# The FFN's first product in seven block products for the last two token tiles, with W1's operand sums kept in DRAM

## The chip, the cores and the metric

The kernel runs on all 8 cores of one Trainium2 chip (trn2). The eight sequences of the batch are spread over them, one to a core, and no core needs anything from another. The metric is the device time of the slowest core in microseconds. A difference under 2% is called no change.

## The reference

Two layers act on x of shape (8, 2048, 1024). What matters here is the end of the second one, a dense mixture of 8 experts, in which every expert is computed for every token:

```python
x = x + attn0(layernorm(x)) + ffn0(layernorm(x))
xn = layernorm(x)
x = x + gated_linear_attention(xn) + ffn1(xn)

# ffn1: N tokens, D = 1024, H = 2048, E = 8 experts
h = gelu(einsum('nd,edh->neh', xf, w1) + b1)
y = einsum('neh,ehd->ned', h, w2) + b2
out = (y * norm_g[:, None, None]).sum(axis=1)
```

## The kernel before

The FFN is cut into 4 token tiles of 512 tokens and, for each tile, 32 **chunks** of 512 hidden columns (all experts in a row), 128 chunks in all, numbered c = 0 to 127. In a chunk, TensorE makes four **a units** (`("a", n)`, the first product h = x W1 of 128 hidden columns each, 24 matmuls of 512 columns) and seven **p units** (`("p", n)`, the second product h W2). Both factors are split into a bf16 high and low part, so each product is three bf16 matmuls: high by high, high by low, low by high.

The second product is already done in seven block products: a 2 by 2 block product is made from seven products of sums of blocks (instead of eight), and the results are added up into 2 by 2 output blocks. For it, sums of the four gelu blocks are made by VectorE in `HF` (`h_adds`), cast by ScalarE to `HCH` and completed by VectorE to `HCL` (`h_low`). The sums of W2's blocks are made once by GpSimd in 256 **prep tasks**: the SP queue loads blocks into `PIN` (`prep_load`), GpSimd adds them in `PT`, ScalarE casts the high parts to `PO` (`act_prep`), GpSimd subtracts to get the low parts, and SP stores 448 KB to the DRAM scratch `w2c` (`prep_store`). From there each p unit loads 512 KB into a ring of three, `W2R` (`w2_load`).

W1 has no such store: for every chunk, SP loads four blocks in f32 to `STG` (`stage_load`), ScalarE casts them to `W1H` and VectorE subtracts to `W1L` (`act_split`, `dve_split`). The layer-normed x of a token tile lies in `XH`, `XL`, which are loaded at chunks 32, 64 and 96 (the **turns**, where the p units go first and the a units last, `TURN`).

The order of units in a chunk is a list written out by hand (`ORDER`, `TURN`), and all engines walk through the same list, each with its own waits. At eight places of each chunk (`POINTS`, a **point**) every engine also does one step of side work: in chunks 0 to 8 the rest of the second layernorm (`pe_side`, first loop), from then to chunk 105 the gated linear attention (8 groups of 96 points, 12 chunks, each; weights come in slabs of 256 KB, `SLAB`), and on GpSimd, ScalarE and SP one prep task. With one task to a point the 256 tasks end in chunk 31. Units use four PSUM banks in turn (`bank_free`): a unit can start once the unit four places ahead of it has been read out, an a unit by ScalarE's gelu, half a p unit by VectorE's addition to `ACC` (`y_add`).

Of the kernel before, what the change touches and what calls it, by code (L numbers as in the profile page):

```python
# [5 lines left out]
F32 = mybir.dt.float32  # L6
# [15 lines left out]
NC = 128  # L22
# [38 lines left out]
def split_units(c, ev):  # L61

    if c + 1 >= NC:
        return ()
# [4 lines left out]

def cast_pair(c, ev):  # L70

    if c >= NC:
        return None
    return ({("a", 1): 0, ("a", 3): 1} if turns(c) else {("p", 0): 0, ("p", 4): 1}).get(ev)
# [42 lines left out]
def build_program():  # L117
# [21 lines left out]
    xl_d = scr("xl_s", [NCH * 128, 1024], BF16)  # L139
    w2c_d = scr("w2c_s", [32 * 7 * 128, 2048], BF16)  # L140
# [7 lines left out]
    def pack(start, *specs):  # L148
# [24 lines left out]

    HME, CWB, CWX, VTIL = pack(FB + 8 * KB, ("HME", [128, 512], F32, 4), ("CWB", [128, 512], F32, 4),
# [17 lines left out]
    (XNF, BUF1, BUF2, V, OB, SLAB, QBD, ATS, HS, KTL, TH, ZS) = pack(  # L192
# [3 lines left out]
        ("KTL", [128, 512], F32, 4), ("TH", [128, 1024], F32, 4),  # L196
        ("ZS", [64, 256], F32, 4))
    OGF, = pack(XB + 16 * KB, ("OGF", [128, 2048], F32, 4))
# [56 lines left out]
    p_add, p_hi, p_lo = sem("p_add"), sem("p_hi"), sem("p_lo")  # L255

# [8 lines left out]

    def prep_load(e, m):
        cp, p, h = m // 8, m % 8 // 4, m % 4
        if m >= 3:
            e.wait_ge(p_lo, m - 2)
        for b, place0 in ((0, 2), (1, 0)):  # L270
            e.dma_start(out=view(PIN, (m % 3) * 512 + place0 * 128, [[128, 2], [1, 128]]),
                        in_=bass.AP(w2_d.tensor, (4 * cp + 2 * p + b) * 131072 + h * 128,
                                    [[1024, 128], [512, 2], [1, 128]])).then_inc(pf_in[m % 3], 16)

    def prep_store(e, m):
        cp, p, h = m // 8, m % 8 // 4, m % 4
# [24 lines left out]
    def bank_free(t, kind, k, n, q=0):  # L301
# [4 lines left out]
        if pk == "a":  # L306
# [30 lines left out]
    with nc.Block() as blk:  # L337
# [3 lines left out]
        def _(e):  # L341
# [79 lines left out]
            def ln1_stores(s):  # L421
                if s % LSLOT == 4 and s < 12 * LSLOT:
# [7 lines left out]
                    e.dma_start(out=xh_d[rows, :], in_=SH[:, p * 1024:(p + 1) * 1024]).then_inc(st_out[p], 16)  # L430
# [1002 lines left out]
```

## Time and profile before

| | us |
|---|---|
| time before, median of 3 runs (lowest, highest) | 6573.7 (6555.2, 7734.2) |
| time of the profiled execution | 6561.8 |
| its span on the slowest core (core 5) | 6560.2 |
| span of the fastest core | 6510.2 |
| PE busy in the span | 6390.1 (97%) |

The profiled execution is the one that the rows below come from. Its time is 1.6 us more than its span, and 12 us less than the median. The trace is that of core 5. A timeline row gives the start, the length, the engine, the line, the tiles and the shape; a matmul's own length contains its way through the array, so what a stream of matmuls costs is read from start to start.

### The profile page before, as it was taken

Reading aid. Unit: us, or ns where it says so; the run is one execution under the profiler, and the core shown is the slowest. Engines: PE = TensorE matmul, PEld = TensorE weight load, DVE = VectorE, ACT = ScalarE, POOL = GpSimd, SP = SyncE. Lnnn points to the kernel's source line nnn. Section 1 sums busy time; section 2 is a strip of 40 time slices with the busy share of each in tenths; the row PEclk is TensorE's granted clock in tenths of the full one; section 3 lists DMA queues with packets and bytes.
Section 4 is the critical chain, followed back from the end, with each engine's and each line's share of the span. In section 5 each row is a group of like instructions: output and inputs, shape, how many; then the busy total and the mean of one; then the engine's idle time right before and its main releaser. Section 6 shows DMA issues by size and latency. Waiting matters only on the chain.

```text
span 6560.2 us, 84290 instructions; the slowest of 8 cores (6510.2 to 6560.2 us)
## 1 busy us (share of the span) xinstructions
PE 6390.1 (97%) x27888; PEld 3063.7 (47%) x27888; DVE 3433.5 (52%) x4849; ACT 1783.8 (27%) x2121; POOL 1168.2 (18%) x1542
## 2 busy tenths in 40 slices
PE   8789999999999999999999999999999999999999
PEld 5234445444445444544444454445444444444444
DVE  4567656554645454454445544544454554555555
ACT  2433343333322221222122222222221222222221
POOL 4355677777630000000000000000000000000000
PEclk8799999999999999999999999999999999999999
DMA  5388888888874444434443544444344444444444
GB/s 160 109 237 240 258 256 245 264 261 257 239 232 167 141 147 158 148 132 161 150 151 133 188 149 143 138 167 144 133 157 154 161 152 157 146 146 151 151 151 145
DMA packets 676213, 1145.17 MB, mean 175 GB/s; under 512 B 45704, under 2 KB 406792, under 8 KB 675792
## 3 DMA queue, kind: packets, MB, share of 16 engines
q1 hardware_dynamic: 675792, 1139.79, 54.5%
q8 instruction: 236, 3.87, 0.2%
q14 instruction: 185, 1.52, 0.1%
HBM read 982.32 MB, written 157.29 MB: 174 GB/s over the span
## 4 chain that ended last, share of the span: by engine, by line
PE 86%; DMA 4%; DVE 3%; issue 1%; POOL 1%; DVEq 1%; ACT 1%; POOLq 1%; SPq 1%; ACTq 0%
PE ps L835 12%; PE ps L837 12%; PE ps L836 12%; PE ps L851 10%; PE ps L852 10%; PE ps L853 10%; PE ps L692 9%; PE ps L682 3%; DMA PIN<-w 2%; DMA W2R<-w2c_s 1%; PE ps L698 1%; PE ps L707 1%; POOL PO L524 1%; POOLq L538 1%; PE ps L613 1%
## 5 line engine op out<-in xcount | busy, mean ns | idle before, releaser
L1374 DVE TENSOR_TENSOR ACC<-ps,ACC 128x512 f32<-128x512 f32 x1736 | 1173.8, 690 | 1412.3 <-PE ps L853 1381.1
L835 PE MATMUL ps<-XH,W1H 128*128 128x512 bf16 x4096 | 1558.0, 380 | 39.8 <-DVE ACC L1374 33.9
L836 PE MATMUL ps<-XL,W1H 128*128 128x512 bf16 x4096 | 1557.8, 380 | 0.0
L837 PE MATMUL ps<-XH,W1L 128*128 128x512 bf16 x4096 | 1557.4, 380 | 0.0
L851 PE MATMUL ps<-W2R,HCH 128*128 128x512 bf16 x3584 | 1365.1, 381 | 50.9 <-DMA W2R<-w2c_s 49.4
L852 PE MATMUL ps<-W2R,HCH 128*128 128x512 bf16 x3584 | 1364.8, 381 | 0.0
L853 PE MATMUL ps<-W2R,HCL 128*128 128x512 bf16 x3584 | 1364.2, 381 | 0.0
L1023 ACT ACTIVATE HF<-ps,B1S 128x512 f32<-128x512 f32 x512 | 352.6, 689 | 3672.7 <-PE ps L837 3650.7
L1349 DVE TENSOR_TENSOR HF<-HF 128x256 f32<-128x256 f32 x256 | 114.9, 449 | 1198.7 <-ACT HF L1023 1198.7
L1080 DVE TENSOR_TENSOR W1L<-STG,W1H 128x1024 bf16<-128x1024 f32 x512 | 660.6, 1291 | 7.5 <-ACT W1H L862 7.5
L835 PEld LDWEIGHTS ps<-XH,W1H 128*128 128x128 bf16 x4096 | 402.8, 98 | 549.0 <-issue 105.4
L836 PEld LDWEIGHTS ps<-XL,W1H 128*128 128x128 bf16 x4096 | 401.8, 98 | 525.3 <-issue 74.7
L837 PEld LDWEIGHTS ps<-XH,W1L 128*128 128x128 bf16 x4096 | 401.8, 98 | 486.9 <-issue 6.3
L1360 DVE TENSOR_TENSOR HCL<-HF,HCH 128x1792 bf16<-128x1792 f32 x256 | 528.0, 2062 | 110.4 <-ACT HCH L1031 96.8
L851 PEld LDWEIGHTS ps<-W2R,HCH 128*128 128x128 bf16 x3584 | 353.6, 99 | 495.8 <-issue 117.2
L852 PEld LDWEIGHTS ps<-W2R,HCH 128*128 128x128 bf16 x3584 | 351.9, 98 | 455.9 <-issue 68.8
L853 PEld LDWEIGHTS ps<-W2R,HCL 128*128 128x128 bf16 x3584 | 352.0, 98 | 427.3 <-issue 7.7
L1031 ACT ACTIVATE HCH<-HF 128x1792 bf16<-128x1792 f32 x256 | 434.3, 1696 | 409.1 <-DVE HF L1354 402.9
L862 ACT ACTIVATE W1H<-STG 128x1024 bf16<-128x1024 f32 x512 | 535.1, 1046 | 13.2 <-DMA STG<-w 13.2
L692 PE MATMUL ps<-SLAB,XNF 128*128 128x512 f32 x1024 | 481.2, 592 | 0.0
L524 POOL TENSOR_TENSOR PO<-PT,PO 128x512 bf16<-128x512 f32 x256 | 350.4, 1369 | 0.0
L524 POOL TENSOR_TENSOR PO<-PIN,PO 128x384 bf16<-128x384 f32 x256 | 262.1, 1024 | 208.6 <-ACT PO L873 208.4
(153 smaller groups left out, 4040.3 us busy)
## 6 DMA issues: line engine op xcount, KB each, us to landing
W2R<-w2c_s SPq DMA_DIRECT2D x896, 512.0 KB, 4.8
STG<-w SPq DMA_DIRECT2D x512, 512.0 KB, 4.3
w2c_s<-PO SPq DMA_DIRECT2D x256, 448.0 KB, 5.8
PIN<-w SPq DMA_DIRECT2D x512, 128.0 KB, 5.3
SLAB<-wv SPq DMA_DIRECT2D x128, 256.0 KB, 4.7
SLAB<-wg SPq DMA_DIRECT2D x128, 256.0 KB, 4.7
SLAB<-wo SPq DMA_DIRECT2D x128, 256.0 KB, 4.4
SLAB<-wq SPq DMA_DIRECT2D x64, 256.0 KB, 4.7
```

The costliest lines, as they stand in the source:

```text
L524: op = q.tensor_tensor(view(PO, o + 128, [[256, n], [1, 128]]), src.rearrange("p (a b) -> p a b", b=128), view(PO, o, [[256, n], [1, 128]] ...
L692: mm = t.matmul(bank(b0 + ch), src[:, ch * 1024 + dc * 128: ch * 1024 + dc * 128 + 128], SLAB[:, (idx % 4) * 512:(idx % 4) * 512 + 512], s ...
L835: t.matmul(hb, W1H[:, wc: wc + 128], xh, start=(dc == 0), stop=False)
L836: t.matmul(hb, W1H[:, wc: wc + 128], xl, start=False, stop=False)
L837: mm = t.matmul(hb, W1L[:, wc: wc + 128], xh, start=False, stop=(dc == 7))
L851: t.matmul(yb, HCH[:, hcol: hcol + 128], wh, start=(p == 0), stop=False)
L852: t.matmul(yb, HCH[:, hcol: hcol + 128], wl, start=False, stop=False)
L853: mm = t.matmul(yb, HCL[:, hcol: hcol + 128], wh, start=False, stop=(p == 1))
L862: s.activation(W1H[:, u * 1024:(u + 1) * 1024], STG[:, (n % 2) * 1024:(n % 2 + 1) * 1024], AF.Copy).then_inc(w_hi, 1)
L1080: v.tensor_tensor(W1L[:, u * 1024:(u + 1) * 1024], STG[:, (n % 2) * 1024:(n % 2 + 1) * 1024], W1H[:, u * 1024:(u + 1) * 1024], ALU.subtrac ...
L1360: v.tensor_tensor(HCL[:, hcol: hcol + 1792], HF[:, 0:1792], HCH[:, hcol: hcol + 1792], ALU.subtract).then_inc(h_lo, 1)
L1374: op = v.tensor_tensor(ya, yb, ya, ALU.add)
```

## The change

For chunks 64 to 127 (`SEVEN` = 64, the last two token tiles) the first product too is made from seven block products. An a unit (now seven to a chunk) is 24 matmuls of 256 columns, each with its own weight load of 128 columns, so 168 matmuls instead of 96 make a chunk's first product. The sums of x's blocks (`XO`, 3.5 MB a tile in place of the 2 MB of `XH`, `XL`) and of W1's blocks (`w1c`, 512 KB to an a unit) are made by GpSimd in 272 more prep tasks, in the second token tile, and kept in DRAM. In the last two tiles the a units load them to a ring of three, `W1R` (`w1_load`); the casts and subtractions of W1 (`act_split`, `dve_split`) go there. ScalarE copies the first product of a chunk to `G0`, VectorE merges the other six into `G0`, `G1`, `G2` in seven additions (`merge`), and the gelus are eight of 256 columns instead of four of 512. The order of units and points in these chunks is `ORDER7`, `TURN7`, `POINTS7`. In chunks 3 to 8, the high and low parts of x of the last two tiles are no longer made and stored.

```diff
+SEVEN = 64
+PROD1 = ((1, 2), (0, 0), (4, 4), (5, 5), (2, 6), (3, 3), (6, 1))
+ORDER7 = (("a", 0), ("p", 5), ("a", 1), ("p", 6), ("a", 2), ("p", 0), ("a", 3), ("p", 1), ("a", 4), ("p", 2),
+          ("a", 5), ("p", 3), ("a", 6), ("p", 4))
...
+    NTASK = 528
...
+            def w1_load(ar):
+                if not 0 <= ar < 7 * (NC - SEVEN):
+                    return
+                cp, i = (ar // 7) % 32, ar % 7
+                if ar < 3:
+                    e.wait_ge(h_mm, 4 * SEVEN)
+                else:
+                    e.wait_ge(f_mm, ar - 2)
...
+                k = cp * 7 + PROD1[i][1]
+                e.dma_start(out=W1R[:, (ar % 3) * 2048:(ar % 3 + 1) * 2048],
+                            in_=w1c_d[k * 128:(k + 1) * 128, :]).then_inc(w1r_in[ar % 3], 16)
...
-            for m in range(256):
+            for m in range(NTASK):
...
+                        bank_free(t, "a", c, n)
+                        for d in range(4):
+                            xc = PROD1[n][0] * 2048 + d * 512
+                            xh, xl = view(XO, xc, [[256, 2], [1, 128]]), view(XO, xc + 128, [[256, 2], [1, 128]])
+                            for u in range(2):
+                                wc = (ar % 3) * 2048 + u * 1024 + d * 256
+                                hb = view(ps, fbank("a", c, n) * 512 + u * 256, [[128, 2], [1, 128]])
+                                t.matmul(hb, W1R[:, wc: wc + 128], xh, start=(d == 0 and u == 0), stop=False)
+                                t.matmul(hb, W1R[:, wc: wc + 128], xl, start=False, stop=False)
+                                mm = t.matmul(hb, W1R[:, wc + 128: wc + 256], xh, start=False,
+                                              stop=(d == 3 and u == 1))
+                        mm.then_inc(f_mm, 1)
...
+            def merge(c, n):
+                if n == 0:
+                    return
+                k = c - SEVEN
+                v.wait_ge(f_mm, 7 * k + n + 1)
...
+                pb = bank(fbank("a", c, n))
+                for to, of in ((), ((G1, G0),), ((G0, G0),), ((G2, G0),), ((G1, G2),), ((G2, G2), (G0, G0)),
+                               ((G0, G0),))[n]:
+                    op = v.tensor_tensor(to[:], pb, of[:], ALU.add)
+                op.then_inc(f_add, 1)
```

What moves is seen on two engines. First VectorE in a chunk late in the kernel, with no side work. The HF rows are `h_adds`, ACC is `y_add`, HCL is `h_low`, W1L the split of W1. Before:

```order
L1349 TENSOR_TENSOR HF<-HF 128x256
L1350 TENSOR_TENSOR HF<-HF 128x256
L1352 TENSOR_TENSOR HF<-HF 128x256
L1354 TENSOR_TENSOR HF<-HF 128x256
L1374 TENSOR_TENSOR ACC<-ps,ACC 128x512 x2
L1360 TENSOR_TENSOR HCL<-HF,HCH 128x1792
L1374 TENSOR_TENSOR ACC<-ps,ACC 128x512 x2
L1080 TENSOR_TENSOR W1L<-STG,W1H 128x1024
L1374 TENSOR_TENSOR ACC<-ps,ACC 128x512 x4
```

The same place after the change, from the end of a chunk into the next (G_70, G_71 and G_103 are `G0`, `G1` and `G2`, and L1565 is `merge`):

```order
L1520 TENSOR_TENSOR HF<-HF 128x256
L1540 TENSOR_TENSOR ACC<-ps,ACC 128x512 x2
L1526 TENSOR_TENSOR HCL<-HF,HCH 128x1792
L1540 TENSOR_TENSOR ACC<-ps,ACC 128x512 x2
L1565 TENSOR_TENSOR G_71<-ps,G_70 128x512
L1540 TENSOR_TENSOR ACC<-ps,ACC 128x512 x2
L1565 TENSOR_TENSOR G_70<-ps,G_70 128x512
L1540 TENSOR_TENSOR ACC<-ps,ACC 128x512 x2
```

The four splits of a chunk are gone, and seven additions out of PSUM stand between the additions to ACC.

Second the SP queue around the turn at chunk 64. Before:

```order
L444 DMA W2R_62<-w2c_s 128x2048 x2
L360 DMA STG_57<-w1 128x1024
L489 DMA XH_53<-xh_s 128x4x1024
L489 DMA XL_54<-xl_s 128x4x1024
L444 DMA W2R_62<-w2c_s 128x2048
```

After:

```order
L519 DMA W2R_62<-w2c_s 128x2048
L587 DMA XO_68<-xo_s 128x7168 x2
L551 DMA W1R_69<-w1c_s 128x2048 x2
L478 DMA SLAB_98<-wg1 128x512
L349 DMA w1c_s<-PO_65 128x7x256
L336 DMA PIN_63<-w1 128x2x128 x2
L519 DMA W2R_62<-w2c_s 128x2048
```

Between two loads of W2R there now stand the two halves of XO, two loads of W1R, a slab and a prep task's store and loads; the load of W1's block to STG, which stood ahead of XH, is gone.

## Rows read from the trace of the kernel before

**Rows 1.** The page: busy time of PE; GpSimd and DRAM traffic in 40 slices.

```profile
PE 6390.1 (97%) x27888; PEld 3063.7 (47%) x27888; DVE 3433.5 (52%) x4849; ACT 1783.8 (27%) x2121; POOL 1168.2 (18%) x1542
POOL 4355677777630000000000000000000000000000
GB/s 160 109 237 240 258 256 245 264 261 257 239 232 167 141 147 158 148 132 161 150 151 133 188 149 143 138 167 144 133 157 154 161 152 157 146 146 151 151 151 145
```

**Rows 2.** The page: the chain that ended last, by line.

```profile
PE ps L835 12%; PE ps L837 12%; PE ps L836 12%; PE ps L851 10%; PE ps L852 10%; PE ps L853 10%; PE ps L692 9%; PE ps L682 3%; DMA PIN<-w 2%; DMA W2R<-w2c_s 1%; PE ps L698 1%; PE ps L707 1%; POOL PO L524 1%; POOLq L538 1%; PE ps L613 1%
```

**Rows 3.** Groups by form, whole span: first and second product, and a weight load.

```profile
L835 PE MATMUL ps<-XH,W1H 128*128 128x512 bf16 x4096 | 1558.0, 380 | 39.8 <-DVE ACC L1374 33.9 <-DVE XL L1188 4.9 <-DVE ACC L1380 1.0
L851 PE MATMUL ps<-W2R,HCH 128*128 128x512 bf16 x3584 | 1365.1, 381 | 50.9 <-DMA W2R<-w2c_s 49.4 <-DVE ACC L1374 1.1 <-issue 0.2
L835 PEld LDWEIGHTS ps<-XH,W1H 128*128 128x128 bf16 x4096 | 402.8, 98 | 549.0 <-issue 105.4
```

**Rows 4.** Timeline of PE at three places; and line 806's weight loads.

```profile
2459.52 0.38 PE L835 MATMUL ps<-XH,W1H 128*128 128x512 bf16 x1
2459.73 0.38 PE L836 MATMUL ps<-XL,W1H 128*128 128x512 bf16 x1
...
1212.10 1.04 PE L806 MATMUL ps<-EYE,OB 128*128 128x128 f32 x8
...
L806 PEld LDWEIGHTS ps<-EYE,OB x128: 137/140/143, 1211.9 to 5498.3; 128*128 128x128 f32 x128
```

**Rows 5.** Window without side work, line 835 alone.

```profile
5709.00:6097.00 388.00, 120.90 (x319) 31.31 (x320) 1.00 0.44 149
```

**Rows 6.** Line 953, once a group of 12 chunks: groups 0 to 1 and 2 to 3.

```profile
L953 ACT ACTIVATE ZS<-ps,SM x2: 452/454/455, 755.8 to 1376.0; 64x256 f32<-64x256 f32 x2
...
L953 ACT ACTIVATE ZS<-ps,SM x2: 469/470/470, 1996.5 to 2602.2; 64x256 f32<-64x256 f32 x2
```

**Rows 7.** Waits of PE: total, times, longest; 756 to 1376, then 2602 to 3208.

```profile
PE ps L835 <- DVE ACC L1374: 6.1, 1, 6.1
PE ps L851 <- DMA W2R<-w2c_s: 3.4, 1, 3.4
...
PE ps L835 <- DVE ACC L1374: 0.3, 1, 0.3
```

**Rows 8.** Timelines of VectorE and PE at 1459, of VectorE at 2687.

```profile
1458.73 6.16 DVE L1266 TENSOR_TENSOR_SCAN BUF<-SEG,BUF 128x128 f32<-128x128 f32 x8
...
1469.89 0.58 PE L835 MATMUL ps<-XH,W1H 128*128 128x512 bf16 x1 [5.60 <-DVE ACC L1374]
...
2686.82 2.62 DVE L1266 TENSOR_TENSOR_SCAN BUF<-SEG,BUF 128x128 f32<-128x128 f32 x8
```

**Rows 9.** Turns: PE's waits from 3500 to 5300; SP queue; a window at chunk 96.

```profile
PE ps L851 <- DMA W2R<-w2c_s: 11.8, 2, 7.8
...
5168.96 0.38 SPq L489 DMA_DIRECT2D XH<-xh_s  x1
...
5175.00:5180.00 5.00, 0.94 (x4) 0.23 (x3) 0.87 (x2) 0.00 (x0) 0.00 (x0) 0.94 1.05 408
```

**Rows 10.** Windows: PE, PEld, DVE, ACT, POOL busy, clock, DMA share, GB/s.

```profile
1000.00:1400.00 400.00, 396.45 (x1730) 190.21 (x1729) 223.92 (x284) 147.09 (x215) 285.62 (x375) 1.00 0.88 256
...
5800.00:6200.00 400.00, 400.00 (x1855) 181.32 (x1853) 219.51 (x290) 103.68 (x104) 0.00 (x0) 1.00 0.43 149
```

**Rows 11.** Groups by form, 2300 to 2900 for VectorE, whole span for ScalarE.

```profile
L1374 DVE TENSOR_TENSOR ACC<-ps,ACC 128x512 f32<-128x512 f32 x168 | 114.4, 690 | 166.5 <-PE ps L853 164.3
L1080 DVE TENSOR_TENSOR W1L<-STG,W1H 128x1024 bf16<-128x1024 f32 x48 | 58.4, 1216 | 0.0
...
L1023 ACT ACTIVATE HF<-ps,B1S 128x512 f32<-128x512 f32 x512 | 352.6, 689 | 3672.7 <-PE ps L837 3650.7
```

**Rows 12.** Waits of PE from 480 to 800 us.

```profile
PE ps L851 <- DMA W2R<-w2c_s: 14.0, 8, 3.7
PE ps L835 <- DVE ACC L1374: 10.0, 5, 5.3
```

More of the change, by code:

```diff
@@ L51, in order, with is_point @@
 def order(c):
-    return TURN if turns(c) else ORDER
+    if c < SEVEN:
+        return TURN if turns(c) else ORDER
+    return TURN7 if turns(c) else ORDER7
+def is_point(c, ev):
+    return ev in (POINTS if c < SEVEN else POINTS7)
 def chunk_of(c, kind, n):
@@ L67, in split_units, with sum_pair @@
     return {("p", 6): (0,), ("p", 1): (1,), ("p", 3): (2,), ("p", 4): (3,)}.get(ev, ())
+def sum_pair(c, ev):
+    if c >= NC:
+        return None
+    if c < SEVEN:
+        return {("a", 1): 0, ("a", 3): 1}.get(ev)
+    return ({("a", 5): 0, ("a", 6): 1} if turns(c) else {("p", 2): 0, ("p", 4): 1}).get(ev)
 def cast_pair(c, ev):
@@ L73, in cast_pair, with low_pair, gelus_before @@
         return None
-    return ({("a", 1): 0, ("a", 3): 1} if turns(c) else {("p", 0): 0, ("p", 4): 1}).get(ev)
+    if c < SEVEN:
+        return ({("a", 1): 0, ("a", 3): 1} if turns(c) else {("p", 0): 0, ("p", 4): 1}).get(ev)
+    return sum_pair(c, ev)
+def low_pair(c, ev):
+    if c < SEVEN or c >= NC:
+        return cast_pair(c, ev)
+    return ({("a", 5): 0, ("a", 6): 1} if turns(c) else {("a", 5): 0, ("p", 4): 1}).get(ev)
+def gelus_before(c):
+    return 4 * c if c <= SEVEN else 4 * SEVEN + 8 * (c - SEVEN)
 def prep_core_inputs(inputs, c):
@@ L491, in _ @@
                                         ).then_inc(xhl_in, 16)
-                    if c % 32 == 0 and c and x == 10:
+                    if c % 32 == 0 and c and x == len(order(c)) - 1:
                         tt = c // 32 - 1
@@ L1016, in _ @@
                 for kind, n in order(c):
-                    if kind == "a" and c < NC:
+                    if c >= SEVEN and c < NC:
+                        act_seven(s, c, (kind, n))
+                    elif kind == "a" and c < NC:
                         hp = 2 * c + n // 2
@@ L1403, in _ @@
                     k = chunk_of(c, kind, n)
+                    p = sum_pair(c, (kind, n))
+                    if kind == "a" and c >= SEVEN and k is not None:
+                        merge(c, n)
+                    if p is not None:
+                        h_adds(2 * c + p)
                     if kind == "p" and k is not None:
```

190 lines of the change are left out of this document (144 added, 46 removed).

## Prediction

> **What bounds the kernel now.** I read the page's busy line and slices first: PE is busy 97% of the span, GpSimd works only in the first 13 of 40 slices, and DRAM traffic is near 250 GB/s while it does and near 150 afterwards [rows 1]. The chain of work that ended last then says that the kernel is one stream of matmuls: lines 835 to 837 (first product) hold 36% of it, lines 851 to 853 (second product) 30%, the attention's matmuls most of the rest [rows 2]. The groups show that PE hardly ever stands still before the two products: 40 us before line 835, 51 before line 851, in the whole span [rows 3]. So an edit counts by what it takes from PE's stream, and by the waits that it puts into it. A matmul's record (380 ns) is no price, as it contains the way through the array; the timeline gives 0.21 to 0.22 us from start to start for 512 bf16 columns [rows 4]. The window without side work has 319 matmuls of line 835, at 32 a chunk 9.97 chunks, in 388.0 us, so 38.9 us a chunk; divided by its 96 + 84 matmuls that is 216 ns each, with no gap left over [rows 5].
>
> **The matmuls taken away.** A chunk's first product goes from 96 matmuls of 512 columns to 168 of 256. The nearest row for the new form is the eight transposes of line 806. The group spans 1.04 us from first start to last end; with 0.27 us for the last one's own length that is 0.77 us for seven steps, 110 ns each [rows 4]. They are f32 with 128 columns, which this trace runs at the pace of 256 bf16 columns (half of 216 is 108), and each has its own weight load. So 168 x 109.5 ns = 18.4 us against 96 x 216 ns = 20.7 us: 2.35 us less a chunk, and over 64 chunks **-150 us**. The weight loads are the doubt, since there are 72 more and each must fit under a shorter matmul. A bf16 load's record is 98 ns [rows 3], just under the spacing; the loads of line 806 last 140 ns and still stand 110 ns apart [rows 4], so loads overlap and a record is not what one occupies. I take 109.5 ns. The lower bound is 108 (-166 us), the upper 113 ns (-111 us).
>
> **The prep tasks in the second tile.** GpSimd, idle after chunk 31, now works on to chunk 65, and SP, ScalarE and the DMA engines with it. That is not on PE's path in itself, but the first tile shows its price. Line 953 runs once in each attention group. From group 0 to 1, with prep tasks at every point, 620.2 us pass; from group 2 to 3, without, 605.7 [rows 6]. So a group of 12 chunks costs 14.5 us more with prep tasks. Of this, two waits are seen: PE waits 6.1 us for VectorE and 3.4 us for a load of W2R, where the quiet group has 0.3 us [rows 7]. The first is the scan of line 1266: beside GpSimd its eight instructions take 6.16 us, without it 2.62, and PE's next a unit then finds its bank unread [rows 8]. After such a wait PE's first matmuls come at the half clock (0.58 us long instead of 0.38 [rows 8]), which is part of the rest. The change puts two whole groups (2 and 3) and the first two thirds of group 4, with its scan, beside prep tasks, and the turn at chunk 32 too: 2 x 14.5 + 9 = **+38 us**. At least the three scans remain (+18); if group 4 and the turn each cost a full one and more, it is +60. Traffic is what the first tile had, 256 GB/s at 0.88 of the DMA engines' time [rows 10], since tasks, slabs and both weight streams are the same in kind.
>
> **The last two tiles beside PE.** VectorE loses four splits of 1.22 us a chunk and gains seven merges out of PSUM, for which an addition of the same shape costs 0.69 us [rows 11]: 4.9 against 4.8 us, so its load stays near 22 us of a chunk that becomes 36.5 us. ScalarE loses four casts and gains one copy and the overhead of four more gelus, of which one of 512 columns lasts 0.69 us [rows 11]; it is idle most of the time. What is new is that an a unit's bank is now freed by VectorE. Every bank must be read within the next three units, which in the new order always last 1.3 + 1.3 + 2.6 = 5.2 us; before it was as little as 3 x 1.3 = 3.9 us after a p half. The place to watch is again the scan with the table loads around it, which without GpSimd is just met (0.3 us [rows 7]). Following its instructions through the new order, with the scan next to the chunk's last merge and sums, I get one or two us late, in the three groups left: **+5 us** (0 to +20). DMA: a chunk without side work moves 14 x 0.52 = 7.3 MB in 36.5 us, 201 GB/s. That is over the 150 of before and under the 256 that the first tile sustains [rows 10], and each ring load is issued five units ahead of its use, some 13 us. I cost it at nothing; what hides it is that lead.
>
> **The turns.** Before, PE waited twice for W2R at the turns at 64 and 96, 7.8 us and 4.0 (11.8 together) [rows 9], because a load for the fourth p unit stands behind 2 MB of XH and XL. Now it stands behind 3.7 MB of XO (at 64 also behind 1.0 MB of W1R and a prep task). At the 408 GB/s that such a moment reaches [rows 9], 1.6 MB more are 4 us, at 64 some 8 us. Against it, XH was itself late: before the turn the queue waited for a split of W1 to free STG, and that load and its wait are gone from the last two tiles, which gives about 4 us back each time. Net **0** at 96 and a few us at 64, which I put at **+2 us** together (-10 to +15).
>
> **The second layernorm.** Eight of its twelve blocks no longer make and store high and low parts: two fewer stores and one fewer wait of SP, a ScalarE copy and a VectorE subtraction (about 1.2 us) less in each. PE waits 14.0 us for W2R and 10.0 for VectorE in these chunks [rows 12]. A third of that is **-8 us** (-24 to 0).
>
> **Sum.** -150 + 38 + 5 + 2 - 8 = -113 us. On the profiled execution's 6561.8 us that is 6449 us; the median of before lies 12 us higher, and against it the forecast is 6461 us, a ratio of 0.983. Against the median the 2% that can be told from no change are 131 us, so the edge is 6442 us, and the sum stands 18 us short of it.
>
> **Rivals.** (1) *The prep tasks cost less, the rest gives more.* Only the scans' waits return (+18 instead of +38), and the layernorm gives half of its waits (-12): -150 + 18 + 5 + 2 - 12 = -137, so 6437 us, just beyond the edge. For it: of a group's 14.5 us only 9.5 are explained by waits. Against it: both first-tile groups last over 620 us, the one without any turn as well [rows 6]. 0.30. (2) *The weight loads set the pace of the 256-column matmuls.* This is the one that ends on the other side. If a step takes t ns, the first product costs 168 t against 20.7 us; with the other terms at +37 the change gains nothing at t = 120 ns and is 2% slower from t = 132 ns. At 113 ns the time is 6499 us, at 135 ns 6735. For it: 98 of 109 ns is a thin margin, and the trace has no bf16 matmul under 512 columns. Against it: the 140 ns loads at 110 ns spacing [rows 4]. 0.08, of which 0.04 slower by over 2%. The Trainium skill (TensorE: Matmul & The Clock Gate, the mechanism of row and column tiling) has a rule by which this would happen: weight loads overlap a running matmul only in a different row group, and these all use every row. By that rule a step would be the stream and the load in a row, some 205 ns, and the change a loss of hundreds of us; the same rule would have made the 512-column steps over 300 ns, and they are 216 [rows 5], so I give it no chance beyond rival 2's. (3) *VectorE's merges come too late in every chunk.* Seven additions that used to be ScalarE's business are now on PE's way to its banks; one us a chunk makes +64 us, 6525 us. For it: VectorE also waits for gelus and casts between them. Against it: its load is unchanged and the spacing of banks grows. 0.08, of which 0.01 slower.
>
> **How the numbers follow.** My forecast keeps 0.54. All low bounds together give -166 + 18 + 0 - 10 - 24 = -182, all high ones -111 + 60 + 20 + 15 + 0 = -16; they won't meet on one side. I take 6410 to 6535: it holds the forecast, rival 1, the 113 ns case and the one us a chunk, and leaves out the large losses of rival 2. Faster by over 2%: rival 1 and a small part of the forecast's own spread, 0.33. Slower: 0.05. Within 2%: 0.62.
>
> **What would show it.** In the profile after: matmuls of line 952 to 954 start 109 to 110 ns apart, and a late chunk lasts 36.5 us in place of 38.9; line 953's counterpart shows about 620 us from group 2 to 3, and the scan in groups 2 to 4 takes some 6 us; GpSimd is busy to about slice 22; PE's waits after chunk 66 sum to under 15 us, the turn at 96 among them at 2 to 5 us. It is wrong if the new matmuls stand wider, if PE waits for line 1565 in ordinary chunks, or if the second tile's groups stay near 606 us.

## The result and the profile after

The changed kernel takes 0.9955 of the time before (95% interval 0.9935 to 0.9975): within 2%, and a real gain of under 1%. By that ratio the gain is 29 us, and between the two profiled executions it is 42 (6519.66 us against 6561.77), where 113 were forecast. Of the eight executions of each kernel five of after and three of before ran with a lower clock on one die or both (median of all eight 6945.5 us after, 6564.4 before), so every comparison here uses undisturbed executions, or the cores of an undisturbed die. Of after these are 6518.3, 6519.3 and 6519.7 us; of before 6540 to 6574 us, with a median of 6548.

The page of after, the lines that answer to [rows 1] and [rows 2], and four groups that answer to [rows 3]:

```profile
PE 6252.2 (96%) x32496; PEld 3508.0 (54%) x32496; DVE 3568.6 (55%) x5033; ACT 1889.9 (29%) x2721; POOL 2422.6 (37%) x3174
POOL 5454567776766677767677400000000000000000
GB/s 172 139 248 217 226 243 248 265 256 254 245 263 254 256 237 266 246 257 239 258 250 240 249 220 184 168 203 190 188 170 209 196 206 190 194 203 202 202 202 192
DMA PIN<-w 10%; PE ps L983 8%; PE ps L984 8%; PE ps L985 8%; PE ps L807 6%; PE ps L952 6%; PE ps L954 6%; PE ps L953 6%; PE ps L967 3%; PE ps L968 3%; PE ps L969 3%; POOL PO L630 3%; PE ps L797 2%; POOLq L644 2%; SPq L336 2%
L983 PE MATMUL ps<-W2R,HCH 128*128 128x512 bf16 x3584 | 1375.1, 384 | 112.8 <-DMA W2R<-w2c_s 99.7
L952 PE MATMUL ps<-XO,W1R 128*128 128x256 bf16 x3584 | 977.6, 273 | 8.1 <-DMA W1R<-w1c_s 8.1
L967 PE MATMUL ps<-XH,W1H 128*128 128x512 bf16 x2048 | 790.8, 386 | 52.8 <-DVE ACC L1540 47.6
```

GpSimd now works through 23 slices. PE's wait for W2R before the second product doubled, from 49.4 us to 99.7. The old first product has half its matmuls left and still the larger wait for VectorE, 47.6 us against 33.9. So the loss sits in the first two tiles, where the new product is not used. This page is of core 3, whose granted clock was 0.81 for some 155 us about the start of group 0, and core 5, the one of the rows of before, had 0.78 to 0.81 in its first 240 us; so the 42 us between these two executions is rougher than the 29 of the ratio. The rows of after below are of core 4.

**The new product.** Timeline of PE in a late chunk, then two windows of core 4: line 952 alone over exactly ten chunks, and all engines (PE, PEld, DVE, ACT, POOL, clock, DMA share, GB/s).

```profile
5899.82 0.27 PE L953 MATMUL ps<-XO,W1R 128*128 128x256 bf16 x1
5899.93 0.27 PE L954 MATMUL ps<-XO,W1R 128*128 128x256 bf16 x1
...
5842.00:6206.00 364.00, 152.39 (x560) 54.66 (x559) 1.00 0.68 202
...
5800.00:6200.00 400.00, 400.00 (x2769) 270.70 (x2767) 233.98 (x341) 81.67 (x119) 0.00 (x0) 1.00 0.69 203
```

The steps stand 110 ns apart (mean over the whole span 109.3). Line 952 runs 56 times a chunk, so 560 are ten chunks in 364.0 us: 36.4 us a chunk in place of 38.9. PE is busy all of the 400 us at 202 GB/s. These are the forecast's numbers (109.5, 36.5, 201).

**The first two tiles.** Line 1086 runs once in each attention group, as line 953 did before [rows 6]; the two rows are groups 2 to 3 and the last two groups. Then PE's waits in the second tile (total, times, longest) and from 3750 us to the end.

```profile
L1086 ACT ACTIVATE ZS<-ps,SM x2: 454/454/454, 1982.5 to 2607.7; 64x256 f32<-64x256 f32 x2
...
L1086 ACT ACTIVATE ZS<-ps,SM x2: 469/469/469, 4444.3 to 5022.9; 64x256 f32<-64x256 f32 x2
```

```profile
PE ps L983 <- DMA W2R<-w2c_s: 52.6, 19, 13.8
PE ps L967 <- DVE ACC L1540: 17.4, 3, 6.3
PE ps L952 <- DMA W1R<-w1c_s: 7.6, 1, 7.6
...
PE ps L983 <- DVE ACC L1540: 5.6, 5, 1.4
PE ps L983 <- DMA W2R<-w2c_s: 4.6, 1, 4.6
PE ps L983 <- ACT G L1154: 1.0, 1, 1.0
```

Group 2 lasts 625.2 us on this core where the quiet one was 605.7 and 620 was forecast; the late group lasts 578.6. From 1850 to 3700 us (the second tile and the turn at chunk 64) PE waits 19 times for a load of W2R, once 13.8 us long (chunk 64), and three times for VectorE, up to 6.3 us. Past chunk 66 all waits together are 11.2 us, and the turn at 96 costs 4.6.

The scan of group 2, and the first matmuls after the wait that it makes, to be set beside [rows 8]:

```profile
2071.56 5.46 DVE L1431 TENSOR_TENSOR_SCAN BUF<-SEG,BUF 128x128 f32<-128x128 f32 x8
...
2081.95 0.59 PE L967 MATMUL ps<-XH,W1H 128*128 128x512 bf16 x1 [6.32 <-DVE ACC L1540]
2082.33 0.63 PE L968 MATMUL ps<-XL,W1H 128*128 128x512 bf16 x1
```

After standing 6.3 us PE starts its next matmuls up to 0.43 us apart instead of 0.216, at a granted clock of 0.50 (2082 to 2084.5 us). On this core 16 bf16 steps of group 2 and 30 of group 3 go by at that pace, 3 and 6 us beyond the waits themselves; in the quiet group 2 of before it is 2 steps.

**The whole by stages**, in us, worked out from that once-a-group line. Each figure is the median over the cores that were undisturbed in that stretch (mean granted clock over 0.965 in it, over 0.917 in the start, where PE often stands): the start of group 0 (layernorm and the rest ahead of it), the seven intervals between groups, and from the start of the last group to the end. Group 1 holds the turn at chunk 32, group 4 the turn at 64 and the first five chunks of the new form (worth 12 us). "Die" is the median span of an undisturbed die, over all executions on that chip, less that of the kernel before on the same chip; before's dies lie up to 25 us apart there, so it holds to a few us. The kernels other than before and after are those of the next section.

| kernel | start | g0 | g1 | g2 | g3 | g4 | g5 | g6 | rest | die |
|---|---|---|---|---|---|---|---|---|---|---|
| before | 717 | 617.2 | 618.4 | 605.7 | 605.7 | 615.8 | 605.7 | 605.7 | 1525.7 | 0 |
| after | 730 | 621.6 | 639.7 | 634.5 | 627.6 | 631.8 | 578.3 | 578.6 | 1444.7 | |
| e1_product_alone | 727.5 | 616.5 | 617.6 | 605.7 | 605.7 | 606.5 | 578.3 | 578.6 | 1444.0 | -138 |
| e2_prep_alone | 722 | 616 | 631.2 | 624.8 | 621.5 | 626.0 | 605.7 | 605.9 | 1526.2 | +58 |
| e3_prep_traffic | 719 | 615.2 | 629.9 | 615.0 | 607.1 | 617.5 | 605.7 | 605.9 | 1527.0 | +28 |
| e4_prep_gpsimd | 722 | 620.3 | 622.0 | 610.2 | 614.0 | 625.8 | 605.7 | 605.9 | 1524.8 | +27 |
| e5_after_again | 725.5 | 617.9 | 633.6 | 632.9 | 623.0 | 629.5 | 578.3 | 578.6 | 1446.4 | -53 |
| e6_hold_turn | 730.5 | 622.9 | 634.2 | 629.2 | 617.5 | 630.6 | 578.3 | 578.6 | 1445.2 | -60 |
| e7_hold_heavy | 727 | 619.2 | 627.6 | 610.0 | 607.2 | 629.5 | 581.7 | 578.6 | 1443.4 | -95 |
| e8_after_narrow | 730.5 | 617.3 | 629.1 | 612.7 | 609.5 | 622.8 | 578.3 | 578.6 | 1444.4 | -100 |
| e9_hold_scan | 728.5 | 621.2 | 633.5 | 620.5 | 617.5 | 649.9 | 578.3 | 578.6 | 1443.8 | -52 |
| e10_hold_transfers | 727.5 | 618.3 | 633.5 | 618.8 | 612.7 | 650.8 | 578.3 | 578.6 | 1444.8 | -62 |
| e11_pieces | 727.5 | 617 | 625.8 | 609.7 | 606.8 | 623.0 | 583.5 | 578.6 | 1442.3 | -110 |
| e12_ln_full | 726.5 | 620.6 | 634.6 | 629.3 | 620.1 | 631.5 | 578.3 | 578.6 | 1445.7 | -64 |
| e13_prep_again | 723 | 615.2 | 633.9 | 630.9 | 622.4 | 625.4 | 605.7 | 605.9 | 1526.8 | +67 |
| e14_after_third | 728 | 620.1 | 639.6 | 632.9 | 630.2 | 632.3 | 578.3 | 578.6 | 1445.0 | -39 |
| e15_best | 725 | 621.8 | 628.1 | 611.1 | 606.9 | 623.5 | 583.7 | 578.6 | 1442.3 | -99 |

Without side work every group repeats to 0.3 us; with prep tasks the same kernel differs by several us between chips (g2 of e2 and e13), so only kernels of one chip are compared to a few us: e1 to e4, e5 to e8, e9 to e12, e13 to e15.

### The profile page after: what moved, and what is told of

Same layout as the page of the kernel before. It is cut to its first block, busy times and chain, and to the rows that moved or that the text cites. A ratio compares the mean times of both kernels' runs of the same rounds, so it can differ in the third digit from the quotient of the medians.

```text
span 6518.1 us, 100910 instructions; the slowest of 8 cores (6470.9 to 6518.1 us)
## 1 busy us (share of the span) xinstructions
PE 6252.2 (96%) x32496; PEld 3508.0 (54%) x32496; DVE 3568.6 (55%) x5033; ACT 1889.9 (29%) x2721; POOL 2422.6 (37%) x3174
## 4 chain that ended last, share of the span: by engine, by line
PE 67%; DMA 12%; POOL 5%; POOLq 5%; SPq 3%; DVE 3%; issue 2%; ACT 1%; DVEq 1%; ACTq 0%
DMA PIN<-w 10%; PE ps L983 8%; PE ps L984 8%; PE ps L985 8%; PE ps L807 6%; PE ps L952 6%; PE ps L954 6%; PE ps L953 6%; PE ps L967 3%; PE ps L968 3%; PE ps L969 3%; POOL PO L630 3%; PE ps L797 2%; POOLq L644 2%; SPq L336 2%
## 5 line engine op out<-in xcount | busy, mean ns | idle before, releaser
L983 PE MATMUL ps<-W2R,HCH 128*128 128x512 bf16 x3584 | 1375.1, 384 | 112.8 <-DMA W2R<-w2c_s 99.7
L952 PE MATMUL ps<-XO,W1R 128*128 128x256 bf16 x3584 | 977.6, 273 | 8.1 <-DMA W1R<-w1c_s 8.1
L953 PE MATMUL ps<-XO,W1R 128*128 128x256 bf16 x3584 | 977.5, 273 | 0.0
L954 PE MATMUL ps<-XO,W1R 128*128 128x256 bf16 x3584 | 977.5, 273 | 0.0
L967 PE MATMUL ps<-XH,W1H 128*128 128x512 bf16 x2048 | 790.8, 386 | 52.8 <-DVE ACC L1540 47.6
L968 PE MATMUL ps<-XL,W1H 128*128 128x512 bf16 x2048 | 790.1, 386 | 0.0
L969 PE MATMUL ps<-XH,W1L 128*128 128x512 bf16 x2048 | 789.0, 385 | 0.0
L1149 ACT ACTIVATE HF<-G,B1S 128x256 f32<-128x256 f32 x512 | 231.9, 500 | 1756.7 <-DVE G L1565 1489.8
L1565 DVE TENSOR_TENSOR G<-ps,G 128x512 f32<-128x512 f32 x448 | 303.7, 690 | 776.6 <-PE ps L954 773.0
L630 POOL TENSOR_TENSOR PO<-PT,PO 128x512 bf16<-128x512 f32 x528 | 718.3, 1360 | 0.0
L630 POOL TENSOR_TENSOR PO<-PIN,PO 128x384 bf16<-128x384 f32 x528 | 549.1, 1040 | 234.5 <-ACT PO L1005 234.3
L653 POOL TENSOR_TENSOR PT<-PIN 128x128 f32<-128x128 f32 x512 | 292.7, 572 | 872.2 <-DMA PIN<-w 837.0
L1003 ACT ACTIVATE PO<-PIN 128x384 bf16<-128x384 f32 x528 | 273.7, 518 | 1020.1 <-DMA w1c_s<-PO 487.9
```

The source lines that it names most:

```text
L630: op = q.tensor_tensor(view(PO, o + 128, [[256, n], [1, 128]]), src.rearrange("p (a b) -> p a b", b=128), view(PO, o, [[256, n], [1, 128]] ...
L952: t.matmul(hb, W1R[:, wc: wc + 128], xh, start=(d == 0 and u == 0), stop=False)
L953: t.matmul(hb, W1R[:, wc: wc + 128], xl, start=False, stop=False)
L954: mm = t.matmul(hb, W1R[:, wc + 128: wc + 256], xh, start=False, stop=(d == 3 and u == 1))
L967: t.matmul(hb, W1H[:, wc: wc + 128], xh, start=(dc == 0), stop=False)
L968: t.matmul(hb, W1H[:, wc: wc + 128], xl, start=False, stop=False)
```

## The experiments

**One part alone.** e1_product_alone leaves W1's operand sums out; XO and the ring W1R are filled from another stored tensor of the same size, with the same loads.

```diff
-    NTASK = 528
+    NTASK = 256
-                            in_=w1c_d[k * 128:(k + 1) * 128, :]).then_inc(w1r_in[ar % 3], 16)
+                            in_=w2c_d[k * 128:(k + 1) * 128, :]).then_inc(w1r_in[ar % 3], 16)
```

> The changed kernel without the 272 new prep tasks: W1R and XO are loaded in the same sizes at the same places, but from W2's sums, so the first product of the last two tiles is computed from wrong operands. Theory 1 (the missing gain went to the prep tasks in the second tile, and the new product gives its full 150 us): 6405 to 6425 us on a span of before of 6560, groups 2 and 3 back at 606 us. Rival (the new product itself gives less than 150 us, or the last two tiles have new waits of their own): 6450 us or more, with groups 2 and 3 at 606 us all the same.

It gives -138 us (6397.8 us). A late group of 12 chunks gains 27.4 us, 2.28 a chunk, so 146 us over 64; the start gives back some 7 (727.5 against 719 to 722 in e2 to e4, on the same chip). The turn at 64 is nearly free, as g4 falls by 9.3 of the 12 us that its new chunks are worth. e2_prep_alone is the other half: the kernel before, with all 528 prep tasks of the changed one and the old product.

```diff
-    NTASK = 256
+    NTASK = 528
```

> The kernel before with the 272 prep tasks in the second tile, whose results nobody reads. Theory 1: 80 to 100 us slower than before, about 6650 us, groups 2 and 3 at 627 to 635 us. Rival (the tasks cost what the first tile showed, 12 to 15 us a group, as predicted): 35 to 45 us slower, 6600 us.

It gives +58 us (6595.4 us), half as much again as the forecast for it and between its two expectations. The parts sum to -80; the whole is -39 to -53 (e14, e5), so 27 to 41 us arise only when both are there, as far as figures from different chips can tell.

**GpSimd or the traffic.** e3_prep_traffic keeps every transfer, wait and instruction of e2, but from the second tile's tasks on GpSimd's operations are one column wide per block (W1's sums are not computed). e4_prep_gpsimd keeps GpSimd's work at full width on data that is not renewed, and leaves out these tasks' loads and stores.

```diff
+                w = 128 if m < 256 else 1
-                b21, b22, b11, b12 = (PIN[:, (m % 3) * 512 + k * 128:(m % 3) * 512 + (k + 1) * 128] for k in range(4))
+                b21, b22, b11, b12 = (PIN[:, (m % 3) * 512 + k * 128:(m % 3) * 512 + k * 128 + w] for k in range(4))
```

```diff
-                if m < NTASK:
+                if m < 256:
-                q.wait_ge(pf_in[m % 3], 32 * (m // 3 + 1))
+                if m < 256:
+                    q.wait_ge(pf_in[m % 3], 32 * (m // 3 + 1))
```

> As the prep alone, but GpSimd's additions in the second tile are one column wide, so loads, stores, casts and all waits stay and only GpSimd's time is gone (the sums, which nobody reads, are wrong). Theory A (the SP queue stands at a store until GpSimd is done, and W2R's loads stand behind it): nearly all of the cost goes, under 20 us over before. Theory B (the DMA engines are full, and each extra MB delays W2R): most of the 80 to 100 us stays, 50 us or more over before. The waits for the scan (5 to 6 us a group) go in both.

> As the prep alone, but with no loads and stores for the tasks of the second tile: GpSimd and ScalarE do their full work on what lies in the buffers (the sums, which nobody reads, are wrong), and the SP queue has nothing of it. Theories A and B: only the three scans beside GpSimd are left, 20 to 25 us over before, groups 2 and 3 at 613 to 615 us. Rival C (VectorE slowed by GpSimd is what PE waits for): 50 us or more over before.

+28 and +27 us. e3 lies 8 us above its theory A and far under B; e4 lies 2 above its 20 to 25, and C falls. Their sum is 55 against e2's 58. Windows over the same 570 us of group 2 (PE, PEld, DVE, ACT, POOL, clock, DMA share, GB/s), of before, e2, e3 and e4 in this order:

```profile
2010.00:2580.00 570.00, 569.66 (x2479) 275.53 (x2478) 276.96 (x385) 134.03 (x137) 0.00 (x0) 1.00 0.45 152
```

```profile
2010.00:2580.00 570.00, 559.92 (x2423) 269.48 (x2422) 309.59 (x375) 216.98 (x312) 407.41 (x529) 0.99 0.87 260
```

```profile
2010.00:2580.00 570.00, 567.83 (x2470) 274.10 (x2469) 274.90 (x381) 220.26 (x318) 135.06 (x543) 1.00 0.92 265
```

```profile
2010.00:2580.00 570.00, 564.08 (x2441) 271.24 (x2440) 314.19 (x379) 213.39 (x312) 417.70 (x534) 0.99 0.43 148
```

With the traffic alone (e3) the DMA engines are busy at 0.92 and PE loses 2 us of 570 on the core shown, the mildest; on the others that were undisturbed it is 3 to 8. In the median g2 is 9 us above a quiet group, g3 1, and g1 11 above before's. GpSimd's work alone (e4) makes VectorE 37 us busier with six instructions fewer, and g2 to g4 cost 5, 8 and 10 us. The theory in which a full DRAM path carries the whole price falls; each half has a share. The waits for W2R come for the most part only with both together: PE's waits from 1990 to 3300 us in e2, e3 and e4, and the SP queue's waits from 2010 to 2620 in e2 and e3.

```profile
PE ps L872 <- DMA W2R<-w2c_s: 12.0, 8, 3.7
PE ps L856 <- DVE ACC L1395: 11.1, 2, 5.7
```

```profile
PE ps L858 <- DVE ACC L1397: 4.7, 3, 2.2
```

```profile
PE ps L857 <- DVE ACC L1399: 17.7, 3, 5.9
```

```profile
SPq L300 <- POOL PO L545: 194.5, 81, 6.0
```

```profile
SPq L300 <- POOL PO L546: 30.3, 31, 3.8
```

SP stands 194.5 us in 610 at the store of a prep task, waiting for GpSimd to end it, and the ring loads of W2R are queued behind that store. With GpSimd quick it stands 30.3 us. PE's waits for W2R are 11.3 to 19.3 us over the eight cores of e2, 0 to 5.4 over the undisturbed ones of e3 (core 1, shown, has none) and 0 in e4. The three rows for VectorE are those of the scan: e4 and e3 have three scans in the window, e2 two, so one costs 5.9 us in e4, 5.6 in e2 and 1.6 in e3.

The traces show how the two halves meet. The median load of W2R lands 4.7 us after its issue in this window before, 6.3 us in e2 and 7.2 in e3, so the traffic makes each load slower. But in e3 few are late, as SP issues them in time. Each of the eight loads that PE waited for in e2 (core 1, 1990 to 3300 us) was issued less than 14 us after SP had stood 4 to 7 us at a store, and took 7 to 11 us to land. So slow loads (e3) or a working GpSimd (e4) leave the lead of five units nearly intact, and the two together use it up. No run keeps both at full size and takes the store out of the loads' queue, so how much of the price that place in the queue has is not shown.

e8_after_narrow does e3's edit to the changed kernel, e5_after_again is the changed kernel on that chip.

> The changed kernel once more, on the chip of the three that follow. Theory 1 (its second tile costs 60 us more than the prep tasks cost before, wherever it runs): slowest core 6510 to 6520 us, group 1 near 640, group 2 near 630, group 4 near 632 us. Rival (half of that was the chip of the first run): group 2 and 3 at 620 to 625 us as in the prep alone, 6490 us, with the excess only in group 4, which has the turn at chunk 64.

> The changed kernel with GpSimd's additions of the 272 new tasks one column wide (the first product of the last two tiles is computed from wrong operands); all traffic and waits stay. Theory 1 (what SP waits for is GpSimd's time): 60 us or more under the changed kernel, groups 2 and 3 at 606 to 613 us, the turn's waits halved. Rival (the traffic beside XO and W1R does it): under 30 us.

-53 and -100 us. e5, 6484.6 and 6489.7 us, has the time of its rival and, with g2 at 633, the group 2 of its theory 1, so neither is met. The narrow GpSimd gives back 47, between the two theories' numbers. g2 and g3 fall by 20 and 14, to 7 and 4 us above a quiet group. So in the whole kernel GpSimd's time carries about half of what the prep tasks cost; the scan and SP's queue are the two ways that the traces show.

**Where in a group.** A group's dear places are four points at the scan and nine beside the 1 MB transfers of the attention. A table now says which task a point takes, and held points take none; the tasks pushed back run after the old last one.

```diff
-        return PRE + G0SLOT // 8 * 5 + sp - G0SLOT
+        return task_of[sp]
+
+    def held(sp):
+        c, k = sp // 8, (sp - G0SLOT - LEAD) % GSLOT
+        return sp > 252 and (c in (32, 64) or k in (10, 11, 12, 13, 70, 71, 72, 73, 74, 88, 89, 90, 91))
```

That is e7_hold_heavy. e6_hold_turn holds chunk 64 alone (`return c == 64`), e9_hold_scan the four points at the scan, e10_hold_transfers the nine at the transfers.

> The changed kernel with no prep task at the eight points of chunk 64; all later tasks move eight points on. Theory 1 (at the turn XO and W1R queue behind and beside prep tasks, and SP, held at their stores, is late with W2R and W1R): group 4 falls by 12 to 18 us, PE's wait of 14 us for W2R there to 8 or less and the one of 8 us for W1R to nearly none. Rival (the 3.7 MB of XO alone are the wait): group 4 falls by less than 5 us.

> As the hold at the turn, and no prep task either in chunk 32, near the loads of XNF and x1 and the store of xa in each group (side points 70 to 74 and 88 to 91), nor just ahead of the scan (10 to 13); the tasks run on to chunk 80 instead. Theory 1: each group of the second tile loses about half of its excess over 606 us, group 1 falls to 625, group 2 and 3 to 615, and the whole is 35 to 50 us under the changed kernel. Rival (the DMA engines' load, not the moment, is what costs): the excess moves with the tasks into groups 4 and 5 and the whole gains under 20 us.

e6 missed its theory and fits its rival: the longest W2R wait of the turn only went from between 13.2 and 15.4 us (e5, cores 0 to 3) to between 10.8 and 11.6, and g4 did not fall (629.5 and 630.6), though the waits for W1R there did (6.5 to 9.6 us in e5, 0 to 5.1 here). e7 met its theory: -95 us against -53, g2 and g3 down by 23 and 16 to 610.0 and 607.2. Its PE waits from 1990 to 3300 us and the window of group 2:

```profile
PE ps L994 <- DMA W2R<-w2c_s: 4.4, 2, 4.2
PE ps L978 <- DVE ACC L1551: 3.4, 3, 1.4
...
2010.00:2580.00 570.00, 564.79 (x2442) 271.43 (x2440) 308.27 (x380) 205.29 (x290) 353.31 (x463) 0.99 0.85 246
```

GpSimd is still busy 353 us of 570 and the DMA engines 0.85, so 13 of 96 points carried most of the price of g2 and g3.

> The changed kernel with no prep task at the four points ahead of each group's scan (side points 10 to 13) from chunk 32 on, nothing else. Theory S (half of a second-tile group's excess is VectorE late behind a scan that GpSimd slows): groups 2 and 3 fall from 632 and 625 us to about 622 and 617, the wait of 6 us for VectorE goes. Theory H (the 1 MB transfers beside prep traffic, and SP held at the store, are most of it): they fall by under 8 us each.

> The changed kernel with no prep task near the 1 MB transfers of each group (side points 70 to 74 and 88 to 91) from chunk 32 on, nothing else. Theory H: groups 2 and 3 fall by 12 us or more each, to about 617 and 612, and only the wait for VectorE at the scan is left. Theory S: they fall by under 8 us.

In g2 and g3 the scan's points are worth 9 and 3 us and the transfers' 10 and 7, counted from e12 (described below), which has its tasks at every point on that chip; both held are worth 20 and 13 there (e11, the next one) and 23 and 16 in e7. So both places count, the transfers' at least as much, and their effects roughly add. The levels that S gave for e9 (622, 617) and H for e10 (617, 612) came within 2 us, but the falls are smaller than those theories said, as the groups stand at 629 and 620 in e12 and not at 632 and 625. As whole kernels e9 and e10 stand at -52 and -62, no better than e12's -64: g4 rises by 18 and 19. On core 4 PE waits 20 us for W1R there (3480 to 3900 us) where e12 has 9, beside tasks that now run past the turn at 64 (GpSimd ends at 3750 and 3868 us, in e12 at 3665), which these two do not hold. e7 holds that turn, pushes its tasks further and shows no such rise, nor does e6; that this is what the hold of chunk 64 does is argued, not shown alone.

**The turns.** e11_pieces is e7 with XO, XH and XL loaded in pieces of 0.5 and 0.25 MB, one per unit, instead of all in a row.

```diff
-                        for q in range(2):
-                            e.dma_start(out=XO[:, q * 7168:(q + 1) * 7168],
-                                        in_=xo_d[tt * 128:(tt + 1) * 128, q * 7168:(q + 1) * 7168]).then_inc(xo_in, 16)
+                        xo_piece(e, tt, 0)
+                    if turns(c) and c >= SEVEN and 1 <= x <= 6:
+                        xo_piece(e, c // 32 - 2, x)
```

> As the hold at the heavy points, and the loads of a turn are cut up: XO in seven pieces of 512 KB, XH and XL in eight of 256 KB, one behind each p unit's load of W2R, and the first two of W1R at the last two. Theory Q (a turn's wait is W2R behind 4.7 MB in one queue): the waits of PE at the turns of 64 and 96 go from 11 and 5 us to under 2, groups 1 and 4 lose 8 to 12 us each against the hold, and the whole is 20 us under it, 6400 to 6415 us on an undisturbed die. Rival (what the turn needs in bytes it waits for in any order): under 5 us.

What it is up against is seen in the SP queue at chunk 64, in e5 and then in e1, which has no prep tasks there; and PE's waits there, of e5, e1 and e11:

```profile
3586.07 0.44 SPq L519 DMA_DIRECT2D W2R<-w2c_s  x1
3586.71 1.72 SPq L587 DMA_DIRECT2D XO<-xo_s  x2
3588.62 1.11 SPq L551 DMA_DIRECT2D W1R<-w1c_s  x2
...
3590.51 0.37 SPq L349 DMA_DIRECT2D w1c_s<-PO  x1
3590.99 11.01 SPq L336 DMA_DIRECT2D PIN<-w  x2
3602.41 0.34 SPq L519 DMA_DIRECT2D W2R<-w2c_s  x1
```

```profile
3504.61 0.79 SPq L587 DMA_DIRECT2D XO<-w2c_s  x2
3505.59 0.84 SPq L551 DMA_DIRECT2D W1R<-w2c_s  x2
...
3507.02 0.38 SPq L519 DMA_DIRECT2D W2R<-w2c_s  x1
```

```profile
PE ps L983 <- DMA W2R<-w2c_s: 16.5, 3, 14.3
PE ps L952 <- DMA W1R<-w1c_s: 6.5, 1, 6.5
```

```profile
PE ps L983 <- DMA W2R<-w2c_s: 6.2, 1, 6.2
```

```profile
PE ps L969 <- DMA W1R<-w1c_s: 7.5, 2, 4.6
PE ps L969 <- DMA XO<-xo_s: 4.8, 1, 4.8
```

Behind 3.7 MB of XO and 1 MB of W1R the two loads of a prep task take 11.0 us in SP's queue, and the next load of W2R is issued 16 us after XO; without the task it is 2.4 us. But that hold is a small part of PE's wait, as e6, which has no task at this chunk, shows:

```profile
3567.36 0.81 SPq L598 DMA_DIRECT2D XO<-xo_s  x2
3571.22 0.62 SPq L530 DMA_DIRECT2D W2R<-w2c_s  x1
...
3588.53 0.58 PE L994 MATMUL ps<-W2R,HCH 128*128 128x512 bf16 x1 [10.84 <-DMA W2R<-w2c_s]
```

The load is issued 3.9 us after XO, 12 us sooner, and PE can use it only 17.3 us later, while the DMA engines move 275 to 425 GB/s, busy 0.94 to 1.00 of their time (3572 to 3592 us): it waits behind the bytes of XO and W1R. Taking the task away saves 3 us of 14. In pieces (e11, cores 2 to 7) the W2R wait at 64 shrinks to between 0 and 5.7 us, and at 96 it is gone (4.6 us in after), but at 64 waits of 7.4 to 11.7 us for W1R and 3.3 to 4.8 for XO stand in its place. g4 falls from 629.5 to 623, g1 by 2, and the kernel is 15 us further from before than e7, though on another chip. That is less than theory Q's 20 us, whose waits under 2 us were not met at 64, and more than its rival's 5.

**The layernorm.** e12_ln_full is the changed kernel, but with high and low parts made and stored for all blocks again.

```diff
-                    if ci < 8:
+                    if ci < 16:
-                    t.wait_ge(xl_rdy, min(ci - 1, 8))
-                    if ci >= 10:
-                        t.wait_ge(xnx_rdy, ci - 1)
+                    t.wait_ge(xl_rdy, ci - 1)
```

> The changed kernel with the high and low parts of x of all tokens still made and stored in chunks 3 to 8, as before. My prediction's term: 8 us slower at the first side point of group 0 than the changed kernel. Theory V (with the stores gone PE is early and waits for VectorE's layernorm instead, so the edit gains nothing): within 4 us, or even earlier, with more of PE's waits on W2R and fewer on VectorE.

The start of group 0 is at 726.5 us, against 727.5 to 728.5 in the three kernels on its chip without this edit. So leaving the stores out gained nothing, as theory V said, and it is not what moved the start from the 719 to 723 of the kernels with the old product either: that stays in e12, and its cause stays open. PE's waits from 450 to 760 us, of e5 and of e12:

```profile
PE ps L967 <- DVE ACC L1540: 25.3, 5, 6.4
...
PE ps L983 <- DMA W2R<-w2c_s: 4.3, 1, 4.3
```

```profile
PE ps L981 <- DMA W2R<-w2c_s: 17.2, 9, 3.1
PE ps L965 <- DVE ACC L1538: 12.9, 4, 4.7
```

With the stores left out W2R's waits are 12.9 us less and the waits for VectorE 12.4 us more: one wait took the other's place. The two are from different chips, but e10, on e12's chip, shows the same on cores 4 to 7: 2.5 to 3.4 us for W2R and 24.7 to 27.3 for VectorE, where e12 has 6.3 to 18.9 and 6.7 to 20.8.

**On one chip.** Was e2's +58 the chip, and how much does the changed kernel add to the prep tasks' price? e13_prep_again is e2, e14_after_third is the changed kernel, and e15_best is e11 with e12's layernorm.

> The kernel before with the 272 prep tasks, results unread, once more. Theory chip (groups differ by the chip they ran on): groups 2 and 3 within 3 us of those of the changed kernel beside it. Theory kernel (the changed kernel makes them dearer): 621 to 624 us here against 628 or more beside it.

> The changed kernel, for the third time, on the chip of the run above and with its runs of before. Slowest core of an undisturbed execution 6485 to 6520 us; groups as said there. Group 4 near 630 us, against 625 less 12 for the new form if the turn at 64 cost nothing extra.

> Holds at the turns and heavy points, turn loads in pieces, and the layernorm stores restored as before. If restoring them is a gain as the run with them alone hints: 6405 to 6425 us for the slowest core of an undisturbed die, 5 us or so under the pieces alone (6418 to 6429). If not: the same as those. Against before about 2% faster either way, ratio 0.98 to 0.985.

+67, -39 and -99 us. g2 is 630.9 and 632.9 us in the first two, g3 622.4 and 630.2: the prep tasks bring the high groups by themselves, and the new kernel adds 2 and 8, so the theory of the chip holds for g2 and misses g3. It adds more around: g0 5, g1 6, the start 5, and g4 19 once the 12 us of new chunks are counted. e15 is no faster than e11 (-99, -110). Its undisturbed times are 6431.5 and 6441.9 us against 6536.7 and 6537.4 of before, a ratio of about 0.985, and against 6493.1 of the changed kernel about 0.991. That is faster than both, but by less than the 2% that count as a change.

## Why the prediction was wrong

**The matmuls taken away: right.** -150 us forecast, -146 measured (e1; 109.3 ns, 36.4 us a chunk). A weight load of 98 ns under each step of 109 costs nothing, so rival 2 falls. The Trainium skill's rule (TensorE: Matmul & The Clock Gate, the mechanism of row and column tiling) that loads overlap only in another row group does not hold in this trace: with it a step would be some 205 ns. The same section names the array's background weight buffer as a second case in which a load is pulled ahead, and the trace agrees with that one.

**The prep tasks in the second tile: this is the step that failed.** It was priced at +38 us, two quiet groups turned into first-tile groups at 14.5 us each and 9 for the rest, with +60 as the upper end. Alone it measures +58 and +67. In the changed kernel g1 to g4 together stand 98 us above e1's (2533.6 against 2435.5 us), 84 in e5 (on another chip than e1). The counterpart of [rows 6] shows the size that was off: beside prep tasks g2 and g3 cost 16 to 29 us more than a quiet group (e2, e13, after), not 14.5. The first tile has just one group that lies wholly beside prep tasks and holds no turn, and I took it as the price of a group; it was the cheapest kind (and 11.5 us dearer than a quiet one in the median of the cores, 14.5 on the core of the rows). Why group 0 is cheaper than g2 and g3 with the same kind of tasks is not settled by these runs: they show where in a group the price lies, not that difference. The turn at 32 with tasks beside it adds 13 to 21 us (g1) and group 4 10 in e2 and e13, and my 9 was to hold both. And of the prep step I counted PE's waits, not what its store does to SP's queue, though the trace of before had it: SP stood 220.7 us waiting for GpSimd from 840 to 1800 us (core 4), with W2R's loads behind it.

```profile
SPq L277 <- POOL PO L524: 220.7, 100, 5.8
```

```profile
SPq L348 <- POOL PO L630: 500.1, 198, 7.8
```

The first row is of before, that window; the second of after, 2010 to 3900 us.

**The turns: +2 us forecast, more measured at 64.** At 96 the wait is 4.6 us, as said. At 64 it is 13.8 us for W2R and 7.6 for W1R, where before it was 7.8 [rows 9]; e1 shows 6.2 there. The step that was mis-sized is the price of the bytes: 1.6 MB more at 408 GB/s was to be 4 us, some 8 with W1R and the task, and to be met by the load of STG that is gone. The task held the queue for 11.0 us, but e6 without it still waits 10.8 to 11.6 us for W2R. Group 4 as a whole stands 25 us above e1's, of which this is 15.

**The second layernorm: -8 us forecast, nothing gained.** A third of PE's waits was to go. W2R's waits did, the waits for VectorE grew as much, and e12 with its stores back is as early. Beside it the start of group 0 came 5 to 9 us later than with the old product on the same chip (e1 against e2 to e4, e14 against e13), for a reason that stays open.

**The last two tiles beside PE: +5 us forecast, 5.6 seen.** Past 3750 us PE waits 5.6 us in all for VectorE's additions to ACC, and never for a merge. It is no further loss, as the 146 us above are measured with it. Late groups last 578.3 us; rival 3 falls.

Together, from the table, after against before: -148 for the product (with the waits of the last two tiles in it, so -145 was forecast), +100 for tasks and turns in g1 to g4 where 40 were, +13 at the start where -8 was, and +4 in g0 where nothing was: -31 us, beside the 29 of the ratio. Rival 1, in which the tasks cost only their scans' waits, was the wrong way round: those waits are 11.1 us over two groups in e2, of some 35 that g2 and g3 cost there. The time of 6519 us lies inside the range of 6410 to 6535, near its end; that is in part luck, as the forecast started from 6574 us, and the undisturbed executions of before have a median of 6548.

**What would have shown it.** Spacing, chunk, late waits, the turn at 96 and GpSimd's end (slice 23) came as listed. The scan took 5.5 us, not 6. Group 2 to 3 was the sign, at 625 us on the core shown and 634.5 in the median, against 620.

## What to carry to other kernels

Price side work by the places where it meets something, not by the average of a stage: in this kernel 13 of a group's 96 points (the scan and the 1 MB transfers) held most of the price, and moving the tasks off them and off the two turns (e7) returned 42 us, 39 of it in groups 2 and 3, where only the 13 points differ, with GpSimd still busy 353 us of 570 (407 in e2). Ask of each new step which queue stands still while it waits, and what is queued behind it; the change's gain (2.3 us a chunk in the product) was kept in full, and most of it given back in the tiles ahead: by a scan that GpSimd slows, by ring loads that stand behind a waiting store while the DMA engines are busy, and by 4.7 MB of loads in one go at a turn. One measured group is a price for another only if the same transfers and turns lie in it.

## What the runs showed of the hardware

- Bf16 matmuls of 256 columns step at 109.3 ns, half of the 216 of 512 columns, with a full-row weight load (98 ns record) under each.
- Eight scans of 128x128 on VectorE take 2.65 us beside an idle or narrow GpSimd (e3) and 5.5 to 6.5 us beside one that works through SBUF at full width (e4, 6.54 us), with the traffic gone. The Trainium skill (SBUF — State Buffer, "Who interferes with whom") says that a VectorE instruction with two SBUF inputs contends with GpSimd's reads; this trace agrees, with a factor of over two.

```profile
2061.47 2.65 DVE L1289 TENSOR_TENSOR_SCAN BUF<-SEG,BUF 128x128 f32<-128x128 f32 x8
```

```profile
2053.97 6.54 DVE L1291 TENSOR_TENSOR_SCAN BUF<-SEG,BUF 128x128 f32<-128x128 f32 x8
```

- 259 to 265 GB/s with the DMA engines at 0.90 to 0.93 took 2 to 8 us in 570 from PE (undisturbed cores of e3); 256 to 260 GB/s at 0.87 to 0.89 beside a working GpSimd took 8 to 17 (e2).
- A load of 512 KB that was issued 3.9 us after 3.7 MB of XO, with 1 MB of W1R between, could be used 17.3 us after its issue (e6); the median load of this kind lands in 4.7 us where little else is moved (before, 1990 to 3300 us).
